# Graph layers on one core: layer 3's one-hots in two buffers, group 2 scattered, packed data moved as bf16 parts

## The chip, the core and the metric

The kernel runs on one core of a Trainium2 chip. Its engines are PE (TensorE, matrix products), DVE (VectorE), ACT (ScalarE), POOL (GpSimd, which issues the indirect DMAs here) and SP (SyncE, which issues plain DMAs). They run side by side and wait for each other only through semaphores. The metric is the device time of one execution in microseconds (us); lower is better, and the median of several runs counts.

## The reference

A graph of 4096 nodes with 128 features is given by a dense 0/1 matrix `adj` of 4096x4096 with about four neighbours in a row. Four layers follow each other, each of them x = layernorm(x + layer(x)):

```
x = _layernorm(x + _L0_gnn_ref(adj, x, L0_gnn_attn))   # attention over the neighbours, scores from x
x = _layernorm(x + _L1_gnn_ref(x, adj))                # maximum over the neighbours (0 if none)
x = _layernorm(x + _L2_gnn_ref(x, adj))                # the same again
x = _layernorm(x + _L3_gnn_ref(x, adj, W, a))          # attention over h = x @ W

e = leaky_relu(s_src[:, None] + s_dst[None, :], 0.2)
e = where(adj > 0, e, NEG); out = softmax(e, axis=1) @ h
```

Layer 0 and layer 3 take a softmax of the neighbours' scores and sum the neighbours' rows with it. A row without neighbours gets the mean over all rows.

## The kernel before

**Reading the matrix.** The 64 MB of `adj` come in 32 tiles (t = 0 to 31). ACT turns a tile to bf16, PE folds it with powers of two (`fold`), and DVE searches the folded row for its largest keys (`search`), from which the neighbours' numbers are decoded.

**Groups.** The rows are four groups (g = 0 to 3) of eight tiles. Within a group PE sorts the rows by their number of neighbours (`places`, `permute`), so that chunk c of the eight needs only DEPTH[c] slots (7, 6, 5, 4, 4, 3, 3, 2 from c = 7 down to 0, 34 in all). What does not fit is spilled: eleven pieces of neighbour lists (`SPILL`) are packed into two further slots by PE, with shifted identities as weights (`into_packs`, `lane_map`). A group's data is gathered by POOL, one indirect DMA for each slot of 128 rows, 36 for a group and layer (`gather`, L613), in all four layers.

**An attention layer** (0 and 3) does for each group: `unpack_dst` on PE spreads the packed rows' scores back to the rows they belong to (L892, eleven matmuls of one column); `scores` on DVE adds, applies the leaky relu and subtracts the maximum; ACT takes the exponential; `weigh` on DVE divides by the sum; PE packs the weights of the spilled entries (L877, eleven matmuls of one column); the rows are scaled by their weights, by DVE in layer 0 (L1356) and by ACT in layer 3 (L780); `sums` on PE adds the scaled rows with the identity (L914) and the packed rows with `to_row` (L924), all fp32. Group 3 is done in two parts: chunks 3 to 7, and chunks 0 to 2 as "late".

**The way back.** The sums are in sorted order. In layer 0 `turn_back` brings them home with one-hot matrices on three bf16 parts (L947). In layer 3 DVE writes the one-hots of a group (`turn_rows3`, sixteen operations, L1294), PE multiplies with them (`bring_home`, L1042, 64 matmuls) and ACT copies the result, which SP stores. The one-hots of all groups share one buffer, `sel_mem`. Group 3 is not turned: POOL scatters its rows with eight indirect DMAs (L649).

**What sets the order.** Each engine runs one list written by hand. In the reading phase the lists are the tables `DVE_AFTER`, `PE_AFTER` and `ACT_AFTER`: after tile t the named steps of a group (`score1` is the scores of group 1). In layer 3 the order stands in the loops at the end of each engine's part. A wait for `misc_read` guards a shared PSUM bank of small results. An instruction's name such as `big<-table,index` in the rows is output<-inputs.

Of the kernel before, what the change touches and what calls it, by code (L numbers as in the profile page):

```python
# [14 lines left out]
P = 128  # L15
# [57 lines left out]
def spill_chunk(k):  # L73

    return GT - 1 - served(k)
# [65 lines left out]

def gnn_kernel(nc, x, adj, attn, w, a3, out):
    with ExitStack() as ctx:
# [30 lines left out]
        turn3 = [sel_mem[:, j, :].rearrange("p (c r) -> p c r", c=GT) for j in range(HALVES)]  # L174
# [24 lines left out]
        ident = shifts[:, P:2 * P]  # L199
        ones = sb("ones", [P, P], F32)  # L200
# [16 lines left out]
        held = scratch[:, 1, 0:GT * SLOTS].bitcast(F32).rearrange("p (t s) -> p t s", t=GT)  # L217
        below = scratch[:, 4, 0:CLASSES * GT].bitcast(F32).rearrange("p (l t) -> p l t", l=CLASSES)
# [35 lines left out]
        pack_w = sb("pack_w", [P, NPACK], F32)  # L254
        best_dst = sb("best_dst", [P, 2], F32)
# [26 lines left out]
        d_own = sb("d_own", [P, F], F32)  # L282
# [11 lines left out]
        ps_pack = banks[6][:, 156:156 + NPACK]  # L294
        ps_perm = banks[6][:, 160:160 + GT * DATA].rearrange("p (c d) -> p c d", c=GT)
        ps_totals = [banks[4], banks[5]]
        ps_src = banks[7][:, 32:32 + LONES]
        ps_lone = banks[7][0:LONES, 64:64 + C_ONE + 1]


        def ps_dst(layer):
            return banks[6 if layer else 7][:, 0:NSPILL]

        def ps_wp(layer):
            return banks[6 if layer else 7][:, 16:16 + NPACK]

        def ps_total(c, n=1):
            at = AT[c]
            return ps_totals[at // 4][:, (at % 4) * F:(at % 4 + n) * F]
# [47 lines left out]
        perm_read = sem("perm_read")  # L357
        pack_placed = sem("pack_placed")
# [14 lines left out]
        late_weights = sem("late_weights")  # L373
# [31 lines left out]
        home_copied = sem("home_copied")  # L405
        out_written = sem("out_written")
# [61 lines left out]
        def _(sp):  # L468
# [16 lines left out]
            with sp.If(big_degree == 0):  # L485
# [12 lines left out]
                for g in range(G - 1):  # L498
                    for j in range(HALVES):
                        t0 = g * GT + j * HT  # L500
                        sp.wait_ge(home_copied, g * HALVES + j + 1)
                        sp.dma_start(out_rows[:, t0:t0 + HT, :], ranked[:, t0:t0 + HT, 0:F]).then_inc(out_written, 16)
                sp.wait_ge(out_written, 16 * (G - 1) * HALVES)
# [38 lines left out]
        def _(pool):  # L542
# [97 lines left out]
            with pool.If(big_degree == 0):  # L640
# [6 lines left out]
                def scatter(c):  # L647
                    s = (G - 1) * GT + c
                    pool.indirect_dma_start(out=out, out_offset=bass.IndirectOffsetOnAxis(ap=out_index[:, c:c + 1], axis=0),  # L649
                                            in_=record[:, s, 0:F], in_offset=None).then_inc(out_scattered, 16)  # L650
# [4 lines left out]
                pool.wait_ge(normed_dve, dve_norms(3, G - 1))  # L655
# [1020 lines left out]
```

## Time and profile before

| | us |
|---|---|
| median of 3 runs | 999.1 |
| lowest and highest | 997.22, 1005.57 |
| the profiled execution's own time | 1006.06 |
| its span | 1004.3 |
| PE busy in the span | 532.7 |
| DVE busy | 470.0 |
| ACT busy | 258.5 |
| POOL busy | 580.8 |

The profile is of one execution, and its span is what the rows are counted in. PE is TensorE's matmuls, PEld its weight loads. An fp32 matmul shows as two records. The granted clock is a share of 2.4 GHz, so that 0.50 is 1.2 GHz; its mean over the span is 0.71. Layer 0 lasts to 382 us, with the reading of the matrix in it. Layer 3's gathers are issued from 772 us on.

### The profile page before, as it was taken

How to read it: one execution, taken by the hardware profiler on the slowest of the kernel's cores; microseconds unless marked ns; L12 is line 12 of the kernel's file. 1: busy time of each engine (PE TensorE's matmuls, PEld its weight loads, DVE VectorE, ACT ScalarE, POOL GpSimd, SP SyncE). 2: the span in 40 equal slices, each digit the busy share in tenths (PEclk: the TensorE clock that was granted, in tenths of full speed). 3: DMA queues.
4: the chain of work that ended last, by engine and by line, in shares of the span. 5: the costliest groups of instructions: out<-in, count | busy, mean ns of one | idle time of the engine just before them, and what ended most of it. 6: DMA issues, size and time to landing. Idle time of an engine off the chain costs nothing.

```text
span 1004.3 us, 10750 instructions
## 1 busy us (share of the span) xinstructions
PE 532.7 (53%) x3895; PEld 465.3 (46%) x3908; DVE 470.0 (47%) x1518; ACT 258.5 (26%) x410; POOL 580.8 (58%) x662
## 2 busy tenths in 40 slices
PE   1547699879668973416345203322216134587692
PEld 0114368668667873416345202221216134587692
DVE  5348672982881435465666506153352016153621
ACT  4757662652020121000000001010102032414151
POOL 4104777275175004777777477777773777777602
PEclk9878979959758796859576655555556557596877
DMA  9999997852032002232333222222221222232301
GB/s 361 413 420 419 404 390 248 323 147 47 8 68 45 11 12 51 53 74 54 74 58 70 53 52 65 61 67 61 72 53 48 53 54 53 54 77 54 67 5 41
DMA packets 36985, 119.05 MB, mean 119 GB/s; under 512 B 10680, under 2 KB 22720, under 8 KB 32576
## 3 DMA queue, kind: packets, MB, share of 16 engines
q1 hardware_dynamic: 17664, 79.29, 20.0%
q0 software_dynamic: 18688, 38.83, 18.1%
q8 instruction: 33, 0.54, 0.2%
q10 hardware_dynamic: 576, 0.20, 0.1%
q14 instruction: 24, 0.20, 0.1%
HBM read 107.67 MB, written 10.60 MB: 118 GB/s over the span
## 4 chain that ended last, share of the span: by engine, by line
POOL 34%; PE 29%; issue 13%; DVE 11%; DMA 9%; ACT 2%; SPq 0%; ACTq 0%; DVEq 0%; POOLq 0%
POOL big L613 20%; POOL work L613 13%; DMA work<-in_adj_dram 7%; PE bank L914 7%; PE bank L1042 4%; PE bank L877 4%; PE bank L947 3%; PE bank L977 3%; PE bank L842 2%; DVE sel_mem L1294 2%; PE bank L924 2%; PE bank L892 2%; ACT work L706 1%; DVE sel_mem L1214 1%; DVE moments L1410 1%
## 5 line engine op out<-in xcount | busy, mean ns | idle before, releaser
L613 POOL DMA_INDIRECT big<-table,index x348 | 340.0, 977 | 221.7 <-issue 104.6
L613 POOL DMA_INDIRECT work<-table,index x212 | 200.9, 948 | 64.6 <-issue 64.6
L706 ACT ACTIVATE work<-work 128x4096 bf16<-128x4096 uint32 x32 | 115.7, 3614 | 75.2 <-PE bank L842 41.7
L1009 PE MATMUL bank<-ranked,sel_mem 128*128 128x128 f32 x512 | 67.2, 300 | 96.0 <-DVE sel_mem L1464 96.0
L1009 PEld LDWEIGHTS bank<-ranked,sel_mem 128*128 128x128 f32 x512 | 66.4, 216 | 97.0 <-DVE sel_mem L1464 97.0
L691 ACT ACTIVATE deviation<-variance 128x5 f32<-128x5 f32 (+2 forms) x32 | 6.5, 204 | 406.0 <-DVE variance L1415 406.0
L842 PE MATMUL bank<-work,fold_w 128*128 128x512 bf16 x243 | 74.4, 458 | 1.2 <-issue 0.7
L877 PE MATMUL bank<-score,shifts 128*128 128x1 f32 x176 | 38.4, 350 | 66.6 <-DVE score L1344 66.6
L877 PEld LDWEIGHTS bank<-score,shifts 128*128 128x128 f32 x176 | 38.1, 329 | 67.5 <-DVE score L1344 67.1
L914 PE MATMUL bank<-big,shifts 128*128 128x128 f32 (+1 forms) x324 | 62.2, 368 | 0.0
L1474 DVE TENSOR_REDUCE big<-big 128x128 f32<-128x896 f32 (+5 forms) x24 | 31.2, 1299 | 62.3 <-DMA big<-table,index 61.9
L914 PEld LDWEIGHTS bank<-big,shifts 128*128 128x128 f32 x324 | 57.8, 255 | 1.9
L1474 DVE TENSOR_REDUCE work<-work 128x128 f32<-128x896 f32 (+5 forms) x24 | 31.2, 1301 | 50.2 <-DMA work<-table,index 49.8
L947 PE MATMUL bank<-big,sel_mem 128*128 128x128 bf16 x768 | 47.5, 228 | 11.2 <-issue 8.4
L947 PEld LDWEIGHTS bank<-big,sel_mem 128*128 128x128 bf16 x768 | 46.9, 103 | 12.2 <-issue 11.7
L613 POOL DMA_INDIRECT big<-table,pack_index x12 | 11.7, 971 | 69.7 <-DMA table<-ranked 66.3
L998 PE MATMUL bank<-big,to_row 128*128 128x128 f32 x88 | 14.8, 342 | 63.0 <-DMA big<-table,index 63.0
L1144 DVE MAX8 found<-bank 128x8 f32<-128x128 f32 x128 | 28.3, 282 | 42.1 <-PE bank L842 42.0
L842 PEld LDWEIGHTS bank<-work,fold_w 128*128 128x128 bf16 x256 | 28.9, 113 | 38.6 <-issue 20.6
L892 PE MATMUL bank<-big,to_row 128*128 128x1 f32 x132 | 25.6, 326 | 36.3 <-DMA big<-table,index 23.0
L1022 PE MATMUL bank<-shifts,ranked 128*128 128x128 f32 x32 | 8.9, 435 | 65.8 <-ACT ranked L698 52.5
L998 PEld LDWEIGHTS bank<-big,to_row 128*128 128x128 f32 x88 | 14.0, 253 | 63.6 <-issue 43.9
(221 smaller groups left out, 1004.3 us busy)
## 6 DMA issues: line engine op xcount, KB each, us to landing
work<-in_adj_dram SPq DMA_DIRECT2D x32, 2048.0 KB, 11.9
big<-table,index POOLq DMA_INDIRECT x348, 2.6
work<-table,index POOLq DMA_INDIRECT x212, 2.6
table<-record SPq DMA_DIRECT2D x1, 2112.0 KB, 17.1
table<-ranked SPq DMA_DIRECT2D x8, 258.0 KB, 4.5
sel_mem<-in_x_dram SPq DMA_DIRECT2D x1, 2048.0 KB, 9.2
out_dram<-ranked SPq DMA_DIRECT2D x6, 256.0 KB, 3.2
table<-work SPq DMA_DIRECT2D x4, 325.0 KB, 2.4
```

The lines of the kernel that those rows point to most:

```text
L613: pool.indirect_dma_start(out=got[:, slot, :], out_offset=None, in_=table, in_offset=bass.IndirectOffsetOnAxis(ap=ap, axis=0)).then_inc(la ...
L706: nc.scalar.activation(mask_buf[t % 2], adj_buf[t % 3].bitcast(U32), ACT.Copy, accum_out=row_sum[:, t:t + 1]).then_inc(masked, 1)
L842: last = mm(ps_fold[t % 2][:, :], fold_w[:, k, :], mask_buf[t % 2][:, k * FOLDED:(k + 1) * FOLDED], start=False, stop=(k == FOLDS - 1))
L877: last = mm(to[:, b:b + 1], lane_map(i), column(SPILL[i][0]), start=(i == inside[0]), stop=(i == inside[-1]))
L892: last = mm(ps_dst(layer)[:, i:i + 1], to_row[:, i, :], got[:, PACK_SLOT + b, C_SDST:C_SDST + 1], start=True, stop=True)
L914: last = mm(ps_total(first, n), ident[:, :], rows[:, :, k, :], start=(opens and k == 0), stop=(closes and k == depth - 1))
L947: last = mm(ps_nat[j][:, i * F:(i + 1) * F], turn(g)[:, c, row:row + P], parts[:, part, AT[c], :], start=(c == GT - 1 and i == 0 and part ...
L977: last = mm(ps_lone, lone_w[:, s, :], record[:, s, 0:C_ONE + 1], start=(s == 0), stop=(s == T - 1))
L998: last = mm(ps_spill(i), to_row[:, i, :], got[:, PACK_SLOT + b, 0:F], start=True, stop=True)
L1009: last = mm(ps_own(c)[:, 0, :], sel32[:, t, c * P:(c + 1) * P], ranked[:, g * GT + t, 0:F], start=(t == 0), stop=(t == GT - 1))
L1042: last = mm(ps_nat[j][:, i * F:(i + 1) * F], turn3[j][:, c, i * P:(i + 1) * P], record[:, g * GT + c, 0:F], start=(c == 0), stop=(c == GT ...
L1474: return V.tensor_reduce(totals(got, first, end), rows.rearrange("p c k f -> p c f k"), AX.X, ALU.max)
```

## The change

1. **Packed data as bf16 parts.** The packed lists (numbers up to 127 and 63, exact in bf16) go as two bf16 parts, and the packed scores and the spilled weights are split by DVE into three bf16 parts each (`split3`, five dependent operations). PE moves them with bf16 shift matrices (`shifts_bf`, copied by ACT) as matmuls of 2 or 3 columns instead of one, and DVE adds the parts. `unpack_dst` so waits for DVE's split. The weights' block stands inside `sums` now, behind its first two runs.
2. **One-hots in two buffers.** Group 1's go to `big`, where the gathered rows of groups 0 and 1 lay.
3. **Group 2 scattered, group 3 turned.** `TURNED = [0, 1, 3]`. DVE writes the one-hots of group 3 right behind those of group 1. PE turns group 3 home in two pieces at the end, DVE copies the last half of it.
4. **Group 1's turn home moved** ahead of group 2's sums on PE.
5. **Group 3's rows** are scaled by DVE instead of ACT, its late scores come ahead of the addition of its totals, and its late sums have a bank of their own.

The diff, cut to its core:

```diff
+TURNED = [0, 1, 3]
+SCATTERED = 2
...
-        turn3 = [sel_mem[:, j, :].rearrange("p (c r) -> p c r", c=GT) for j in range(HALVES)]
+        def turn3(g, j):
+            return (big[:, j * GT * HALF:(j + 1) * GT * HALF] if g == 1 else sel_mem[:, j, :]).rearrange("p (c r) -> p c r", c=GT)
...
-                pool.wait_ge(normed_act, act_norms(3, G - 1))
-                for c in range(CUT, GT):
-                    scatter(c)
...
+                pool.wait_ge(normed_act, act_norms(3, SCATTERED))
+                pool.wait_ge(normed_dve, dve_norms(3, SCATTERED))
+                for c in range(GT):
                     pool.indirect_dma_start(out=out, out_offset=bass.IndirectOffsetOnAxis(ap=out_index[:, c:c + 1], axis=0),
...
+                    nc.scalar.copy(shifts_bf[:, :], shifts[:, :]).then_inc(shifts_copied, 1)
...
                 for g in range(G):
                     exponential(G + 1 + g)
-                    scale_rows(G + 1 + g)
+                    if g < G - 1:
+                        scale_rows(G + 1 + g)
+                    else:
+                        exponential(2 * G + 1)
                     normalise(3, g, 0, CUT, GT)
...
+            def pack_weights(layer, g):
+                a = (layer // 3) * G + g
+                pe.wait_ge(spill_split, a + 1)
+                misc_free()
                 for b in range(NPACK):
                     inside = [i for i in range(NSPILL) if SPILL[i][2] == b]
                     for i in inside:
-                        last = mm(to[:, b:b + 1], lane_map(i), column(SPILL[i][0]), start=(i == inside[0]), stop=(i == inside[-1]))
+                        last = mm(ps_wp(layer)[:, 3 * b:3 * b + 3], lane_map_bf(i), w_parts[:, i, :], start=(i == inside[0]), stop=(i == inside[-1]))
...
-            def unpack_dst(layer, g, width):
-                if layer:
-                    pe.wait_ge(gathered_p[g], p_landed(layer))
-                else:
-                    pe.wait_ge(gathered_a[g], a_landed(0))
+            def unpack_dst(layer, g):
+                pe.wait_ge(dst_split, (layer // 3) * G + g + 1)
                 misc_free()
+                for i, (_, size, b, start) in enumerate(SPILL):
+                    d = P - size - start
+                    last = mm(ps_dst(layer)[:, 3 * i:3 * i + 3], shifts_bf[:, P - d:2 * P - d], dst_parts[:, b, :], start=True, stop=True)
...
                     for i, (first, end) in enumerate(runs(lo, hi)):
+                        if hi == GT and i == 2:
+                            pack_weights(layer, g)
...
                 for g in range(G):
-                    unpack_dst(3, g, W3)
+                    unpack_dst(3, g)
+                    if g == 2:
+                        bring_home(1, range(HALVES), 0, GT)
                     sums(G + 1 + g, W3)
-                    if g:
...
-                        bring_home(g - 1)
+                    if g == 1:
+                        bring_home(0, range(HALVES), 0, GT)
                 sums(2 * G + 1, W3)
+                bring_home(2, range(HALVES), CUT, GT)
+                bring_home(2, range(HALVES), 0, CUT)
...
+                if hi == GT:
+                    split3(dst_parts, got[:, PACK_SLOT:PACK_SLOT + NPACK, C_SDST], [dst_left[:, i, :] for i in range(2)]).then_inc(dst_split, 1)
...
                     dve.wait_ge(dst_unpacked, a + 1)
+                    read(V.tensor_reduce(dst_sum[:, :], ps_dst(layer).rearrange("p (i s) -> p i s", s=3), AX.X, ALU.add))
...
-                if layer == 0:
-                    for first, end in runs(lo, hi):
+                if layer and g < G - 1:
+                    spill_weights()
+                else:
+                    for i, (first, end) in enumerate(runs(lo, hi)):
+                        if hi == GT and i == 2:
+                            spill_weights()
...
                     weigh(b, W3)
+                    if g == G - 1:
+                        scores(b + 1, W3)
+                        weigh(b + 1, W3)
                     add_totals(b)
                     normalise(3, g, 0, CUT, GT)
...
-                    if g < G - 1:
+                    if g < 2:
                         turn_rows3(g)
+                    if g == 1:
+                        turn_rows3(G - 1)
+                t0 = (G - 1) * GT + HT
+                dve.wait_ge(home, len(TURNED) * HALVES)
+                V.tensor_copy(ranked[:, t0:t0 + HT, 0:F], ps_nat[1][:, :].rearrange("p (t f) -> p t f", t=HT)).then_inc(last_home_copied, 1)
```

On PE in layer 3, from group 0's turn home on (L892 and L920 unpack scores, L877 and L899 pack weights, L914 and L944 are the sums, L924 and L954 those of packed rows, L1042 and L1078 turn home), before:

```order
L1042 MATMUL bank<-record,sel_mem 128x128 x64
L892 MATMUL bank<-work,to_row 128x1 x11
L877 MATMUL bank<-score,shifts 128x1 x11
L914 MATMUL bank<-work,shifts 128x128 x18
L914 MATMUL bank<-work,shifts 128x256 x4
L924 MATMUL bank<-work,to_row 128x128 x11
L914 MATMUL bank<-work,shifts 128x256 x3
L914 MATMUL bank<-work,shifts 128x128 x2
L1042 MATMUL bank<-record,sel_mem 128x128 x64
```

and now:

```order
L1078 MATMUL bank<-record,sel_mem 128x128 x64
L920 MATMUL bank<-dst_parts,shifts_bf 128x3 x11
L1078 MATMUL bank<-record,big 128x128 x64
L944 MATMUL bank<-work,shifts 128x128 x13
L899 MATMUL bank<-w_parts,shifts_bf 128x3 x11
L944 MATMUL bank<-work,shifts 128x128 x5
L944 MATMUL bank<-work,shifts 128x256 x4
L954 MATMUL bank<-work,to_row 128x128 x11
L944 MATMUL bank<-work,shifts 128x256 x3
L944 MATMUL bank<-work,shifts 128x128 x2
```

Group 1's turn home (with one-hots in `big`) went from behind group 2's sums to ahead of them, but stands behind group 2's unpacking; the packing of weights went into the sums.

On DVE in layer 3, between group 1's normalisation and group 2's scores (L1294 and L1335 write one-hots, L1321 and L1364 are the first additions of the scores), before:

```order
L1428 TENSOR_SCALAR record<-record,norm_scale,norm_shift 128x128 [waits shift_ready]
L1428 TENSOR_SCALAR record<-record,norm_scale,norm_shift 128x128 x2
L1294 TENSOR_SCALAR sel_mem<-bank,row_id 128x512 [waits home]
L1294 TENSOR_SCALAR sel_mem<-bank,row_id 128x512 x15
L1321 TENSOR_TENSOR logit<-work 128x7 [waits gathered_b2,gathered_a2,gathered_p2]
```

and now:

```order
L1484 TENSOR_SCALAR record<-record,norm_scale,norm_shift 128x128 [waits shift_ready]
L1484 TENSOR_SCALAR record<-record,norm_scale,norm_shift 128x128 x2
L1335 TENSOR_SCALAR big<-bank,row_id 128x512 x16
L1335 TENSOR_SCALAR sel_mem<-bank,row_id 128x512 [waits home]
L1335 TENSOR_SCALAR sel_mem<-bank,row_id 128x512 x15
L1162 CAST dst_parts<-work 128x2 [waits gathered_b2,gathered_a2,gathered_p2]
L1163 TENSOR_TENSOR dst_left<-work,dst_parts 128x2 [waits dve_step]
L1164 CAST dst_parts<-dst_left 128x2 [waits dve_step]
L1165 TENSOR_TENSOR dst_left<-dst_left,dst_parts 128x2 [waits dve_step]
L1166 CAST dst_parts<-dst_left 128x2 [waits dve_step]
L1364 TENSOR_TENSOR logit<-work 128x7
```

There are 32 one-hot operations where 16 were, the first 16 without a wait for PE, and the split of the packed scores ahead of the scores.

## Rows read from the trace of the kernel before

**Rows 1.** The page's chain of waits: shares by engine, then by line.

```profile
POOL 34%; PE 29%; issue 13%; DVE 11%; DMA 9%; ACT 2%; SPq 0%; ACTq 0%; DVEq 0%; POOLq 0%
POOL big L613 20%; POOL work L613 13%; DMA work<-in_adj_dram 7%; PE bank L914 7%; PE bank L1042 4%; PE bank L877 4%; PE bank L947 3%; PE bank L977 3%; PE bank L842 2%; DVE sel_mem L1294 2%; PE bank L924 2%; PE bank L892 2%; ACT work L706 1%
```

**Rows 2.** Timeline of POOL, layer 3: start, us, engine, line, operation, tiles, count.

```profile
948.33 0.95 POOL L613 DMA_INDIRECT work<-table,index  x1 [0.31 <-issue]
...
993.77 0.97 POOL L649 DMA_INDIRECT out_dram<-record,out_index  x1 [0.31 <-issue]
```

**Rows 3.** The DMA view, 840 to 1005: issues, KB each, median us to landing.

```profile
out_dram<-ranked SPq DMA_DIRECT2D x6, 256.0 KB, 3.2
...
out_dram<-record,out_index POOLq DMA_INDIRECT x8, 2.3
```

**Rows 4.** Timeline of PE, layer 0.

```profile
151.76 7.71 PE L914 MATMUL bank<-big,shifts 128*128 128x128 f32 x44
...
206.75 4.82 PE L892 MATMUL bank<-big,to_row 128*128 128x1 f32 x22 [6.35 <-DVE side L1266]
...
215.22 4.69 PE L877 MATMUL bank<-scratch,shifts 128*128 128x1 f32 x22
...
224.47 8.85 PE L914 MATMUL bank<-big,shifts 128*128 128x128 f32 x44
...
268.62 2.21 PE L864 MATMUL bank<-data,sel_mem 128*128 128x38 bf16 x64 [4.75 <-DVE sel_mem L1214]
...
321.38 13.09 PE L947 MATMUL bank<-big,sel_mem 128*128 128x128 bf16 x192 [4.67 <-issue]
...
343.74 8.94 PE L914 MATMUL bank<-big,shifts 128*128 128x128 f32 x44
```

**Rows 5.** Timeline of DVE, layer 0.

```profile
28.31 0.38 DVE L1123 CAST data<-record 128x32 bf16<-128x32 f32 x1
...
29.50 0.23 DVE L1127 CAST data<-rest 128x32 bf16<-128x32 f32 x1
...
141.15 0.54 DVE L1321 TENSOR_TENSOR logit<-big,src 128x7 f32<-128x7 f32 x6 [4.28 <-DMA big<-table,index]
...
212.52 0.53 DVE L1321 TENSOR_TENSOR logit<-big,src 128x7 f32<-128x7 f32 x6
...
215.99 5.03 DVE L1356 TENSOR_TENSOR big<-big,score 128x896 f32<-128x896 f32 x6
...
344.45 0.68 DVE L1435 TENSOR_TENSOR ranked<-bank,record 128x512 f32<-128x512 f32 x1
```

**Rows 6.** Windows of PE: stretch, length, busy, clock, DMA share, GB/s.

```profile
222.00:224.00 2.00, 2.00 (x11) 0.50 0.31 68
232.00:234.00 2.00, 2.00 (x15) 1.00 0.29 68
900.00:902.00 2.00, 0.00 (x0) 0.50 0.58 126
```

**Rows 7.** Timeline of PE, layer 3.

```profile
865.24 4.86 PE L877 MATMUL bank<-score,shifts 128*128 128x1 f32 x22 [20.03 <-DVE score L1344]
...
882.66 14.46 PE L1042 MATMUL bank<-record,sel_mem 128*128 128x128 f32 x128
```

**Rows 8.** Timeline of DVE, layer 3.

```profile
862.00 0.60 DVE L1321 TENSOR_TENSOR logit<-big,work 128x7 f32<-128x7 f32 x6 [7.55 <-DMA big<-table,index]
...
889.78 0.86 DVE L1428 TENSOR_SCALAR record<-record,norm_scale,norm_shift 128x128 f32<-128x128 f32 x3
897.15 10.62 DVE L1294 TENSOR_SCALAR sel_mem<-bank,row_id 128x512 f32<-128x512 f32 x16 [6.52 <-PE bank L1042]
```

**Rows 9.** Timeline of ACT, end of layer 0 and layer 3.

```profile
350.11 1.65 ACT L698 ACTIVATE ranked<-ranked,norm_shift,norm_scale 128x128 f32<-128x128 f32 x4 [0.44 <-DVE norm_shift L1422]
355.17 0.75 ACT L681 CAST big<-bank 128x384 bf16<-128x384 f32 x2 [3.41 <-PE bank L924]
...
865.22 10.03 ACT L780 ACTIVATE big<-big,score 128x128 f32<-128x128 f32 x34 [0.92 <-DVE score L1344]
```

More of the change, by code:

```diff
@@ L645, in _ @@
                         gather(layer, g, table, width)
[L647 to L648 removed]
+                pool.wait_ge(normed_act, act_norms(3, SCATTERED))
+                pool.wait_ge(normed_dve, dve_norms(3, SCATTERED))
+                for c in range(GT):
                     pool.indirect_dma_start(out=out, out_offset=bass.IndirectOffsetOnAxis(ap=out_index[:, c:c + 1], axis=0),
[L650 to L657 removed]
+                                            in_=record[:, SCATTERED * GT + c, 0:F], in_offset=None).then_inc(out_scattered, 16)
                 pool.wait_ge(out_scattered, 16 * GT)
@@ L760, in _, with bring_home @@
                         last.then_inc(h_copied, 1)
-                def bring_home(g):
-                    for j in range(HALVES):
+                def bring_home(i):
+                    g = TURNED[i]
+                    for j in range(1 if g == G - 1 else HALVES):
                         t0 = g * GT + j * HT
-                        act.wait_ge(home, g * HALVES + j + 1)
+                        act.wait_ge(home, i * HALVES + j + 1)
                         nc.scalar.copy(ranked[:, t0:t0 + HT, 0:F], ps_nat[j][:, :].rearrange("p (t f) -> p t f", t=HT)).then_inc(home_copied, 1)
@@ L911, in add_runs @@
                         opens = (first, end) in (runs(lo, hi)[0], (3, 5)) if lo else whole is None
-                        closes = lo == 0 and ((first, end) != (0, 1) or layer > 0)
+                        late = layer > 0 and hi_all < GT
+                        if late:
+                            opens = first == 1
+                        closes = lo == 0 and (first == 0 and layer > 0 or first == 1 and not late)
                         for k in range(depth):
-                            last = mm(ps_total(first, n), ident[:, :], rows[:, :, k, :], start=(opens and k == 0), stop=(closes and k == depth - 1))
+                            last = mm(ps_total(first, n, late), ident[:, :], rows[:, :, k, :], start=(opens and k == 0), stop=(closes and k == depth - 1))
                     return last
@@ L1137, in own_scores @@
                 V.tensor_copy(told[:, :], record[:, 0, C_SSRC:C_SSRC + 1]).then_inc(scores_made, 1)
-                split3(data[:, :, D_S:D_S + 3], record[:, :, C_SSRC], [rest[:, i, :] for i in range(2)])
+                do(split3(data[:, :, D_S:D_S + 3], record[:, :, C_SSRC], [rest[:, i, :] for i in range(2)]))
             def search(t):
@@ L1289, in turn_rows3 @@
             def turn_rows3(g):
-                if g:
-                    dve.wait_ge(home, g * HALVES)
+                if g == G - 1:
+                    dve.wait_ge(home, HALVES)
                 for j in range(HALVES):
                     for c in range(GT):
-                        last = V.tensor_scalar(turn3[j][:, c, :], ps_iota, row_id[:, j, g, c:c + 1], None, ALU.is_equal)
+                        last = V.tensor_scalar(turn3(g, j)[:, c, :], ps_iota, row_id[:, j, g, c:c + 1], None, ALU.is_equal)
                 last.then_inc(turn3_made, 1)
@@ L1344, in weigh @@
                 last = V.tensor_tensor(z, z, bc(stat[:, 2, lo:hi], [P, hi - lo, SLOTS], 2), ALU.mult)
-                if layer and hi < GT:
-                    last.then_inc(late_weights, 1)
-                elif hi == GT:
+                if hi == GT:
                     last.then_inc(weights_made, 1)
@@ L1358, in weigh @@
                     dve.wait_ge(pack_weighted, a + 1)
-                    read(V.tensor_copy(pack_w[:, :], ps_wp(layer)))
+                    read(V.tensor_reduce(pack_w[:, :], ps_wp(layer).rearrange("p (b s) -> p b s", s=3), AX.X, ALU.add))
                     rows = got[:, PACK_SLOT:PACK_SLOT + NPACK, 0:F]
```

138 lines of the change are left out of this document (81 added, 57 removed).

## The prediction

> **What bounds the kernel now.** I read the chain of waits first [rows 1]: 34% of it is POOL, nearly all gathers (L613), and 29% is PE, so two engines take turns. The POOL timeline ends its gathers at 948.3 and its scatters at 993.8 [rows 2]. From the end of layer 0 (382 us) to 948.3 only the tables' writes hold POOL, and the change touches nothing there. So what layer 0 gains goes straight through the middle, and layer 3 counts only by what comes after its gathers.
>
> In layer 0 the PE timeline [rows 4] is to be read for group 1: unpacking the packed scores takes 4.82 us at 206.75 and packing the lists 4.69, a block for the weights follows that is as long (4.86 in layer 3 [rows 7]), each 22 records of one column, and only at 224.47 the sums start. The DVE timeline [rows 5] shows who waits: scores ready to begin at 212.52, first scaling at 215.99, long before PE gets to them.
>
> In layer 3 [rows 7, 8] group 1's gathers land at 862.00, the weights' block runs at 865.24, the sums end at 882.66, where PE turns the group before home for 14.46 us, and DVE, idle 6.52 us for that, writes new one-hots from 897.15 for 10.62 us. This cycle repeats for groups 2 and 3.
>
> **The price of the new pieces.** In place of the fp32 blocks of one column stand eleven bf16 matmuls of 2 or 3 columns. None like it is in the trace. From below: 64 bf16 matmuls of 38 columns take 2.21 us with a low clock [rows 4], 0.4 for eleven. From above: 192 of 128 columns take 13.09 us, 0.068 each over both clock levels [rows 4], at the low one at most 0.1, so 1.0. With 0.2 for filling and the semaphore: 0.6 to 1.2. Both rows have the same 128-column bf16 weights and neither the new width, so I take the middle, 0.9.
> A split into three bf16 parts is shown on 128x32: first step 28.31, last ended 29.73, 1.42 us [rows 5]. On 128x2 and 128x11 its five dependent steps are a little shorter; I take 1.2 (1.0 to 1.42), and 1.6 with the three copies ahead of the weights' one. The sum of the parts adds 0.25.
> The copy of the shift matrices on ACT and the two more operations on the packed lists lie where ACT waits for the adjacency and DVE for PE: nothing; without that cover half a microsecond each.
>
> **Layer 0.** The unpacking now starts after DVE's split, so PE, which used to run ahead, waits for DVE, and with it the fold queued behind.
> - Group 0: DVE waits for its gathers until 141.15 [rows 5]. Split 1.2, block 0.9: PE starts the next fold at 143.25, 5 us late; then fold 3.2, lists 0.9, fold 3.0, sums at 150.4 against 151.76 [rows 4], with the weights' block of 0.9 inside them: -0.5.
> - Group 1: from 212.52 split 1.2 and block 0.9 to 214.6, fold 3.9, lists 0.9: sums from 219.4. DVE's first scaled run is there at 215.99 plus 1.9 for the round trip plus 1.05: 218.9, so PE is last. 224.47 less 219.4 is 5.1; less the block inside, -4.2.
> - Group 2: the round trip costs what the old block cost; the sums start one scaled run (1.05) behind the weights and not 4.86: with the block inside -2.8.
> - Group 3: unpacking after the turn back -1.3; sums from 339.0 instead of 343.74 [rows 4], so PE is 3.9 earlier at their end. But DVE now also splits weights (1.6) and waits for the packing until 345, so the normalisation of group 2 starts at 345.7, not 344.45 [rows 5], and ACT ends it at 353.0, not 351.76 [rows 9]. ACT's first copy of the totals, at 355.17 before [rows 9], starts there: -2.2. ACT is what is late next.
> Sum for layer 0: **-9.7**. The gathers of group 3 land well before DVE asks for them.
>
> **Layer 3**, in the frame of the old trace, since the gathers pin it. Group 1 lands at 862.00; the round trip adds 1.85 to the scores. ACT scales the rows, 34 in 10.03 us [rows 9]; PE can start only behind seven of them and then keeps ACT's pace, so of the block's 4.86 nearly all goes there and in the round trip: totals at 882.0 instead of 882.7. Normalised (to 890.6 before [rows 8], 7.8) 889.8. The second buffer: one-hots of group 1 at once, 10.6 us, to 900.4, beside the turn home of group 0 (until 896.3). The wait of 6.5 is gone. But the last group's one-hots follow, to 911.1, and group 2's scores, gathered by 906, wait behind them. PE has group 2's unpacking queued ahead of group 1's turn home, so it stands from 896.3 to 912.3 and its clock falls, as it does at 900 to 902 [rows 6]. Turn home 14.3 and 2.3 for the low start: 913.2 to 929.8. Sums of group 2, all scaled, at the full clock 10.5: 940.3, 12.4 later than before (927.9). It pays back later: no turn home stands ahead of the last sums. Normalised 948.1; group 3's weights 952.8, first run scaled 953.85, sums 965.05, normalised by ACT 970.4. Its turn home of 128 records 14.3, and 1.7 if the clock dips in the gap: 986.4. Copy 0.8, store 3.2 [rows 3]: **990.4**. The scatter of group 2 goes behind the last gather, hidden: ready at 948.1. Before: last scatter at 993.77, landed 2.3 to 3.3 later [rows 2, 3], 996.1 to 997. So **-6.2**.
>
> **Sum**: -15.9. The profiled execution took 1006.06 us, so 990.2; it stands 7 us above the median of the runs. From the median of 999.1 it is **983**.
>
> **What the clock does.** In group 1 of layer 0 the granted clock was 0.50 (1.2 GHz) at 222 to 224, 7 us into the one-column blocks, and 1.00 (2.4 GHz) at 232 to 234, behind 8 us of sums [rows 6]. So I let the low stretch begin with the sums as it did, wherever they start.
> The Trainium skill, TensorE: Matmul & The Clock Gate, Part 1, says that activity releases the throttle. By that the blocks, now gone, were warming the clock for the sums, which would run low for longer; the trace does not agree in group 1.
>
> **Rivals.**
> - **The blocks did bring the clock up.** Then each of three sums of layer 0 and the last of layer 3 stays low 4.8 us longer, and half of it is lost: 4 times 2.4, 9.6. Net -6.3: 993. Against it: rows 6. Chance 0.13.
> - **Layer 0 gives next to nothing**: the round trips over DVE (four of 2.35) and ACT's order take it and only the tail stays, 993. For it: group 0 and the end of group 3. Against: groups 1 and 2. Chance 0.13.
> - **The clock stays up**: no one-column block between fold and sums. In groups 0 and 1 the sums' 44 records then take 5.7 instead of 7.71 and 8.85 [rows 4], 5.2 less, the folds ahead 1.7 less each, and twelve blocks at 0.6 give 3.6: 12.2 more. Net -28: 971. Chance 0.12.
> - **The clock stays down (slower).** PE stands idle where the blocks were (200 to 213 and 896 to 912). If the turns home and sums behind such gaps run at the low clock to their end, each turn home costs 14 more, less the 2 counted, and a sum 10 at most. In layer 3: 24 and 10, +34; less 16, +18: 1017. It decides from 16 us on, one turn home and half a sum. Against it: after 20 us of rest the turn home at 882.66 ran at 0.11 a record, the full clock [rows 7]. Chance 0.06.
>
> **Chances and range.** The forecast (976 to 989) has 0.56. This kernel's runs spread over 8.4 us, so about 1%, 10 us, is what a measurement can tell from no change. Faster by over 1% (below 989.1): most of the forecast, the third rival, a little of the first two: 0.70. Within 1%: 0.23. Slower: 0.07. The range goes to 970 for the third rival and blocks at their lower bound, and to 995 for the first two with the spread of the median.
>
> **What would show it.** Right: eleven-matmul blocks under 1.2 us; sums of layer 0's group 1 about 5 us behind the unpacking, not 13; layer 1's first gather some 10 us earlier; in layer 3 32 one-hots in a row with no wait for PE, PE idle ahead of group 2's unpacking, an end by SP's store and not by a scatter. Wrong: blocks over 1.5 us, a clock at 0.50 through whole sums, or a new wait on POOL in layers 1 to 3.

## The result, and the profile after

| | us |
|---|---|
| before, median of 4 runs | 1000.87 |
| changed, median of 4 runs | 973.98 (971.96 to 977.58) |
| ratio | 0.9733, 95% interval 0.968 to 0.9786 |
| predicted | 983.0, range 970 to 995 |

Faster, as forecast, and by 9 us more than forecast. The changed kernel ran once more beside later experiments: 973.83, ratio 0.9717 (0.9684 to 0.975).

The profiled execution took 973.68 us, span 972.0. In the chain of waits of the changed kernel the share of PE, 29% before [rows 1], is down to 22%, that of POOL up:

```profile
POOL 38%; PE 22%; issue 16%; DVE 14%; DMA 8%; ACT 2%; SPq 0%; ACTq 0%; DVEq 0%; POOLq 0%
```

The POOL timeline (start, duration, engine, line, output<-input) answers [rows 2]: layer 1's first gather (it was at 386.56), the last gather, and the last scatter, which now lies far from the end:

```profile
365.83 0.94 POOL L638 DMA_INDIRECT big<-table,pack_index  x1 [57.48 <-DMA table<-ranked]
...
928.63 0.94 POOL L638 DMA_INDIRECT work<-table,index  x1 [0.30 <-issue]
...
939.98 0.96 POOL L675 DMA_INDIRECT out_dram<-record,out_index  x1 [0.30 <-issue]
```

Between the first and the last of these gathers lie 562.8 us, and 561.8 before: the middle is POOL's and did not move. So the difference splits in two: 20.7 us ahead of it, 12.6 us behind the last gather (56.0 us then, 43.4 now).

PE in layer 0 (same columns; in brackets the idle time before and what ended it) answers [rows 4]:

```profile
142.77 3.59 PE L861 MATMUL bank<-work,fold_w 128*128 128x512 bf16 x8
146.19 0.45 PE L910 MATMUL bank<-scratch,shifts_bf 128*128 128x2 bf16 x11
...
148.43 3.06 PE L944 MATMUL bank<-big,shifts 128*128 128x128 f32 x26
151.61 3.09 PE L944 MATMUL bank<-big,shifts 128*128 128x128 f32 x18
...
209.44 0.46 PE L920 MATMUL bank<-dst_parts,shifts_bf 128*128 128x3 bf16 x11 [14.17 <-DVE dst_parts L1166]
...
214.45 3.15 PE L944 MATMUL bank<-big,shifts 128*128 128x128 f32 x26 [0.42 <-DVE big L1412]
...
279.52 4.67 PE L944 MATMUL bank<-big,shifts 128*128 128x128 f32 x26 [4.22 <-DVE big L1412]
...
303.89 12.17 PE L977 MATMUL bank<-big,sel_mem 128*128 128x128 bf16 x192 [4.67 <-issue]
...
320.23 4.77 PE L944 MATMUL bank<-big,shifts 128*128 128x128 f32 x26 [3.92 <-DVE big L1412]
...
336.70 8.78 PE L977 MATMUL bank<-big,sel_mem 128*128 128x128 bf16 x120 [6.04 <-issue]
```

The blocks take 0.42 to 0.48 us. The sums of groups 0 and 1 open with 26 records in 3.06 and 3.15 us, 0.12 each: full clock. Those of groups 2 and 3, behind a gap of 4 us, open with 4.67 and 4.77.

PE in layer 3, then DVE and SP there, answer [rows 7, 8]:

```profile
891.13 0.45 PE L920 MATMUL bank<-dst_parts,shifts_bf 128*128 128x3 bf16 x11 [15.70 <-DVE dst_parts L1166]
891.44 17.25 PE L1078 MATMUL bank<-record,big 128*128 128x128 f32 x128
908.53 3.07 PE L944 MATMUL bank<-work,shifts 128*128 128x128 f32 x26
...
932.32 5.89 PE L944 MATMUL bank<-work,shifts 128*128 128x128 f32 x26 [3.92 <-DVE work L1412]
...
949.40 17.27 PE L1078 MATMUL bank<-record,sel_mem 128*128 128x128 f32 x128 [3.80 <-issue]
```

```profile
868.81 10.62 DVE L1335 TENSOR_SCALAR big<-bank,row_id 128x512 f32<-128x512 f32 x16
879.35 10.62 DVE L1335 TENSOR_SCALAR sel_mem<-bank,row_id 128x512 f32<-128x512 f32 x16
...
966.72 0.69 DVE L1632 COPY ranked<-bank 128x512 f32<-128x512 f32 x1 [15.75 <-PE bank L1078]
```

```profile
964.65 3.16 SPq L527 DMA_DIRECT2D out_dram<-ranked  x2
```

32 one-hots in a row wait for nobody, PE stands 15.70 us ahead of group 2's unpacking, and the last thing issued is SP's store.

### The profile page after: what moved, and what is told of

Same layout as the page of the kernel before. It is cut to its first block, busy times and chain, and to the rows that moved or that the text cites. A ratio compares the mean times of both kernels' runs of the same rounds, so it can differ in the third digit from the quotient of the medians.

```text
span 972.0 us, 10391 instructions
## 1 busy us (share of the span) xinstructions
PE 456.5 (47%) x3676; PEld 388.8 (40%) x3688; DVE 496.4 (51%) x1645; ACT 245.4 (25%) x374; POOL 581.8 (60%) x662
## 3 DMA queue, kind: packets, MB, share of 16 engines
q1 hardware_dynamic: 17664, 79.29, 20.7%
## 4 chain that ended last, share of the span: by engine, by line
POOL 38%; PE 22%; issue 16%; DVE 14%; DMA 8%; ACT 2%; SPq 0%; ACTq 0%; DVEq 0%; POOLq 0%
POOL big L638 25%; POOL work L638 14%; PE bank L944 6%; DMA work<-in_adj_dram 5%; PE bank L977 4%; PE bank L1078 4%; PE bank L1007 2%; PE bank L861 2%; PE bank L954 2%; DMA big<-table,index 1%; DVE big L1335 1%; DVE sel_mem L1335 1%; DVE sel_mem L1253 1%; DVE moments L1466 1%; DVE sel_mem L1327 1%
## 5 line engine op out<-in xcount | busy, mean ns | idle before, releaser
L944 PE MATMUL bank<-big,shifts 128*128 128x128 f32 (+1 forms) x324 | 56.3, 337 | 19.1 <-ACT big L798 10.6
L920 PE MATMUL bank<-dst_parts,shifts_bf 128*128 128x3 bf16 x88 | 3.6, 167 | 129.5 <-DVE dst_parts L1166 129.5
L944 PEld LDWEIGHTS bank<-big,shifts 128*128 128x128 f32 x324 | 50.7, 223 | 21.4 <-issue 19.4
L920 PEld LDWEIGHTS bank<-dst_parts,shifts_bf 128*128 128x128 bf16 x88 | 3.0, 104 | 130.5 <-DVE dst_parts L1166 87.9
L977 PEld LDWEIGHTS bank<-big,sel_mem 128*128 128x128 bf16 x768 | 47.9, 104 | 14.5 <-issue 14.1
L1028 PE MATMUL bank<-big,to_row 128*128 128x128 f32 x88 | 16.8, 374 | 62.8 <-DMA big<-table,index 62.8
L1028 PEld LDWEIGHTS bank<-big,to_row 128*128 128x128 f32 x88 | 16.1, 285 | 63.5 <-issue 44.6
L859 PE MATMUL bank<-iota,first_row 128*128 128x512 f16 x32 | 14.2, 442 | 50.4 <-ACT work L725 22.4
```

Source lines behind the costliest of these rows:

```text
L944: last = mm(ps_total(first, n, late), ident[:, :], rows[:, :, k, :], start=(opens and k == 0), stop=(closes and k == depth - 1))
L977: last = mm(ps_nat[j][:, i * F:(i + 1) * F], turn(g)[:, c, row:row + P], parts[:, part, AT[c], :], start=(c == GT - 1 and i == 0 and part ...
L1028: last = mm(ps_spill(i), to_row[:, i, :], got[:, PACK_SLOT + b, 0:F], start=True, stop=True)
```

## The experiments

Twelve runs followed the result, of nine new kernels and repeats of three. The stages of the profiled execution of each, read off the POOL timeline and the span (us):

| kernel | first gather of layer 1 | last gather to end | median | ratio to before (95%) |
|---|---|---|---|---|
| before | 386.6 | 56.0 | 1000 to 1002 | 1 |
| changed | 365.8 | 43.4 | 974.0 | 0.9733 (0.9680-0.9786) |
| after_again | 367.9 | 42.4 | 973.8 | 0.9717 (0.9684-0.9750) |
| parts_only | 368.5 | 54.0 | 986.4 | 0.9865 (0.9824-0.9906) |
| order_only | 379.7 | 38.4 | 982.8 | 0.9832 (0.9792-0.9871) |
| scatter_last | 365.8 | 48.9 | 979.4 | 0.9808 (0.9761-0.9856) |
| home_first | 370.8 | 38.5 | 967.3 | 0.9667 (0.9623-0.9711) |
| home_first_again | 369.2 | 34.0 | 967.1 | 0.9671 (0.9639-0.9702) |
| one_column_block | 374.3 | 41.5 | 977.9 | 0.9766 (0.9737-0.9795) |
| wide_block | 376.5 | 41.4 | 980.4 | 0.9783 (0.9761-0.9804) |
| home_fill3 | 369.6 | 31.0 | 967.8 | 0.9655 (0.9636-0.9674) |
| home_fill3_again | 367.3 | 31.9 | 964.4 | 0.9632 (0.9600-0.9664) |
| home_fill_all | 363.6 | 32.4 | 960.5 | 0.9592 (0.9572-0.9612) |
| home_fill_more | 361.4 | 32.4 | 957.1 | 0.9563 (0.9531-0.9595) |

The runs were made on three chips: parts_only, order_only, scatter_last and home_first on one; the one-column and wide blocks, home_fill3 and home_fill_all on a second; the runs named "again" and home_fill_more on a third. Each has its own runs of the kernel before beside it, so between chips the ratios are the safer measure.

### One half of the change at a time

parts_only keeps item 1 and puts layer 3's order, its one buffer, ACT's scaling and the scatter of group 3 back:

```diff
-TURNED = [0, 1, 3]
-SCATTERED = 2
+TURNED = [0, 1, 2]
+SCATTERED = 3
...
-            return (big[:, ...] if g == 1 else sel_mem[:, j, :])...
+            return sel_mem[:, j, :]...
```

> The changed kernel with the bf16 parts alone: order of layer 3, its one buffer of one-hots, ACT's scaling and the scatter of the last group as in the kernel before. Theory A (the middle 20 us come from layer 0's blocks and its clock, the end from the order): layer 1's first gather at 366 (+-1.5) as in the changed kernel, not 386.6; from the last gather to the end 51 to 56 us (before 56.0, changed 43.4), since only the blocks on layer 3's path go; the execution 981 to 985, ratio to before 0.977 to 0.982. Theory B (layer 0 gives only the 9.7 us of the prediction, the rest came with something in the order): first gather at 376 or later, ratio 0.985 or more.

order_only keeps items 2 to 5 and moves the packed data in fp32 as before:

```diff
-                pe.wait_ge(dst_split, (layer // 3) * G + g + 1)
+                pe.wait_ge(gathered_p[g], p_landed(layer))      # layer 0: gathered_a
...
-                    last = mm(ps_dst(layer)[:, 3*i:3*i+3], shifts_bf[...], dst_parts[:, b, :], ...)
+                    last = mm(ps_dst(layer)[:, i:i+1], to_row[:, i, :], got[:, PACK_SLOT + b, C_SDST:C_SDST+1], ...)
```

> The changed kernel with the packed data moved in fp32 one-column blocks as before: second buffer, group 2 scattered, turn back of group 1 ahead, DVE scaling the last group. Theory A: layer 1's first gather stays at 386 (+-1.5), the tail from the last gather to the end is 47 to 51 us (43.4 and one or two blocks of 4.8 on the path, less the slow start they hide), the execution 997 to 1001, ratio 0.990 to 0.996. Theory B (as above): first gather earlier by 5 us or more, ratio under 0.985.

**Measured**: by theory A both missed their ratios, on opposite sides. The parts alone give 14.1 us of the median and not 18 to 23, the order alone 17.7 and not 4 to 10. Theory B had both ratios (0.985 or more, under 0.985) and order_only's earlier first gather, but not that of parts_only, which it put at 376 or later and which came at 368.5. Two things follow.

The 20.7 us of the two profiles in layer 0 are too many. order_only has before's instructions on PE there, and its first gather is at 379.7. By its PE timeline it comes to the unpacking of group 1 at nearly the same time as [rows 4] (206.44, and 206.75 before), and parts from it here, in the same two blocks that took 4.69 and 4.83 us in the profiled execution of before:

```profile
214.38 2.51 PE L896 MATMUL bank<-scratch,shifts 128*128 128x1 f32 x22
216.76 4.41 PE L896 MATMUL bank<-score,shifts 128*128 128x1 f32 x22
```

A block of eleven fp32 matmuls is 2.5 us at full clock and 4.8 at half, and which it gets differs from execution to execution. The profiled execution of before lay 5 to 7 us above the medians, and 386.6 against 379.7 says that most of it is in layer 0; the eight traces of the new parts without additions in layer 0 end it at 365.8 to 370.8. The size of layer 0's part is better taken from the medians: parts_only gives 14.1, 2.0 of them behind the last gather by the traces, so some 12. That agrees with order_only's 379.7 less the 368.1 that the eight traces have on average.

And the halves add up to 31.8 us, while together they gave 26.9. order_only's stretch behind the last gather is 38.4 us, shorter than the changed kernel's 43.4 although it still has the fp32 blocks. The next experiment but one explains it.

### A scatter as the last thing that is issued

```diff
                 for c in range(GT):
+                    if c == GT - 1:
+                        pool.wait_ge(home, len(TURNED) * HALVES)
                     pool.indirect_dma_start(out=out, ...
```

> The changed kernel, but the last of the eight scatters of group 2 waits until the last turn home is complete. Theory A (a program whose last DMA is issued by POOL closes about 6 us later than one whose last DMA is SP's: before, 9.6 us from the end of the last scatter's issue to the span's end, changed 1.7 to 2 from the last store's landing): the scatter is issued at 966.8 to 967.8 and the span ends at 977 to 978, +5 to +6 us, ratio to before 0.978 to 0.980. Theory B (the tail's gain was all order; a scatter lands as a store does): span end 972 to 973.5, +0 to +1.5, ratio 0.973 to 0.975.

**Measured**: +5.4 us in the medians, 979.4 against 974.0; the intervals of the two ratios overlap, and the traces are the stronger evidence. The end of it, SP and POOL of this kernel, span 975.2:

```profile
961.40 3.16 SPq L527 DMA_DIRECT2D out_dram<-ranked  x2
```

```profile
963.71 0.97 POOL L677 DMA_INDIRECT out_dram<-record,out_index  x1 [26.92 <-PE bank L1080]
```

The scatter's issue ends at 964.68 and the span 10.5 us later. SP's last store was issued at the same time here, to 964.56. In the changed kernel the last store's issue ends at 967.81 and the span 4.2 us later; in all eleven traces that end with SP's store it is 2.6 to 4.4. Before, it was 9.6 us from the last scatter (994.74), and 9.6 in parts_only. The effect is that of theory A, though all of it lies some 3 us earlier than expected; what fills the 5 to 8 us more no row shows, and it stays open.

### The turn home ahead of the unpacking

In the changed kernel `unpack_dst` of group 2 waits for DVE's split, which stands behind 32 one-hots, and the turn home of group 1, ready since the first 16 of them, is queued behind it on PE. In fp32 the unpacking waits for its gathers alone, which is why order_only did not pay this.

```diff
                 for g in range(G):
-                    unpack_dst(3, g)
                     if g == 2:
                         bring_home(1, range(HALVES), 0, GT)
+                    unpack_dst(3, g)
                     sums(G + 1 + g, W3)
```

> The changed kernel with group 1's turn home ahead of group 2's unpacking on PE (it stood behind it, and behind 32 one-hots on DVE, idle 15.7 us). Theory A (group 2's chain is late, group 3's scores wait for it: 926.66 on DVE against gathers that land at about 924): the turn home starts at 879.4 and not 891.4, sums of group 2 end at 914.5 and not 919.0, group 3's scores then wait for their gathers and start at 924 to 924.5, all behind them moves along: -2.3 us, ratio to before 0.970 to 0.972. Theory B (the last group is bound by its gathers already): 0 to -0.5.

> The turn home of group 1 first, once more. Theory A (group 3's chain waited for group 2's): -4 to -6 us against the changed kernel on the same chip. Theory B (the first comparison, on another chip than the fillers', was luck): under -2 us.

**Measured**: 967.27 and 967.08, on the chip of after_again 6.7 us less than it, more than twice what the first expectation gave and a little more than the second did. Against before home_first gains 33.3 us: with this loss gone, the whole gives at least what the halves add up to (31.8). PE of home_first, whose last gather is at 932.90, 4.3 later than in the changed kernel's trace:

```profile
884.61 16.80 PE L1078 MATMUL bank<-record,big 128*128 128x128 f32 x128 [4.14 <-DVE big L1335]
901.25 0.42 PE L920 MATMUL bank<-dst_parts,shifts_bf 128*128 128x3 bf16 x11
906.95 4.52 PE L944 MATMUL bank<-work,shifts 128*128 128x128 f32 x26 [5.28 <-ACT work L798]
```

Counted from the last gather, the turn home starts 11.1 us earlier (48.3 ahead of it, and 37.2 before), and group 3's unpacking 4.7 earlier (5.4 ahead, and 0.7). The expectation let group 3's scores wait for their gathers at 924 to 924.5, 4.1 to 4.6 ahead of the last gather at 928.63. There was more room: in home_first the scores start at 927.40, 5.5 ahead of the last gather, and wait for no DMA, and in order_only, where they do wait for one, they start 7.8 ahead of it (935.44 and 943.22).

### What runs ahead of the sums, and the clock

Two kernels put a block of their own on PE ahead of the sums of groups 0 and 1 of layer 0:

```diff
+                for i in range(NSPILL):                     # one_column_block
+                    mm(banks[7][:, 300:301], to_row[:, i, :], ones[:, 0:1], start=True, stop=True)
...
+                for i in range(45):                         # wide_block, rhs: 250 bf16 columns of a constant
+                    mm(banks[7][:, 260:510], ones_bf[:, :], ..., start=True, stop=True)
```

> The changed kernel with one extra block of eleven fp32 matmuls of one column (22 records, as the old blocks) on PE ahead of the sums of groups 0 and 1 of layer 0, into columns that nobody reads; it opens where the clock is at 1.00 in group 0. Theory A (one-column blocks let the clock fall or keep it down, and the bf16 parts gain by that too): the block takes 2.5 us in group 0, behind it the 26 first records of the sums take 4.5 to 5.9 us and not 3.06; group 0's sums end 4.0 to 5.5 later than in the changed kernel, more than the block's own 2.5; layer 1's first gather moves from 365.8 to 370 or later. Theory B (the clock is a matter of the moment of the run, not of what runs before the sums): the 26 records stay at 3.06 to 3.15 in group 0, which they were in all runs of the new parts, and only the block's own time is added.

> The same place, but the extra block is 45 bf16 matmuls of 250 columns, about 4.7 us at full clock. Theory A: the clock stays at 1.00 behind it, 26 records in 3.06 in group 0 and in group 1 too (where some runs of the new parts showed 4.8 to 5.3 and others 3.15); only the block's own time is added. Theory B (any 5 us more of work ahead of the sums shifts them into the low stretch): sums as slow as behind the one-column block.

**Measured**, group 0: the one-column block took 2.51 us and the 26 records behind it 3.15, behind the wide one 3.07. Here one block did not bring a full clock down, as theory B had it. It can: the clock fell from 1.00 to 0.50 in the midst of PE's work in group 0 of before, during the fold behind the block of 141.88, and in order_only behind the block of 148.98. The block of before, then busy time of PE and granted clock (window, us, PE busy and records, clock, DMA share, GB/s) in before and in order_only:

```profile
141.88 2.51 PE L877 MATMUL bank<-scratch,shifts 128*128 128x1 f32 x22
```

```profile
142.00:144.00 2.00, 2.00 (x21) 1.00 1.00 393
144.00:146.00 2.00, 1.95 (x10) 0.78 1.00 399
146.00:148.00 2.00, 2.00 (x9) 0.50 1.01 405
```

```profile
150.00:152.00 2.00, 2.00 (x20) 1.00 0.98 399
152.00:154.00 2.00, 2.00 (x14) 0.60 0.95 363
154.00:156.00 2.00, 2.00 (x12) 0.55 0.99 360
```

order_only shows it once more in group 1, at 217.2, within the second of the two blocks shown in the section on the halves (216.76, 4.41 us). In steps of 1 us from 120 to 380 and from 790 to 960 us, every fall in the twelve traces with the new parts lies in or just behind a gap of PE.

Group 1, where PE has stood still and the clock is at 0.50, in the same view: first before, then one_column_block, then wide_block:

```profile
206.00:208.00 2.00, 1.25 (x6) 0.50 0.94 225
214.00:216.00 2.00, 2.00 (x9) 0.50 0.31 68
222.00:224.00 2.00, 2.00 (x11) 0.50 0.31 68
230.00:232.00 2.00, 2.00 (x15) 0.88 0.17 42
```

```profile
210.00:212.00 2.00, 0.61 (x12) 0.50 0.20 44
214.00:216.00 2.00, 2.00 (x16) 0.50 0.30 63
218.00:220.00 2.00, 2.00 (x11) 0.50 0.16 38
222.00:224.00 2.00, 2.00 (x12) 0.54 0.21 46
224.00:226.00 2.00, 2.00 (x29) 1.00 0.23 55
```

```profile
214.00:216.00 2.00, 1.07 (x13) 0.50 0.32 68
216.00:218.00 2.00, 2.00 (x6) 0.50 0.17 34
218.00:220.00 2.00, 2.00 (x20) 0.68 0.34 72
220.00:222.00 2.00, 2.00 (x21) 1.00 0.15 34
```

PE begins at 206.8, 211.4 and 214.9 and is busy from then on in all three. With three one-column blocks and a fold ahead of the sums the clock rises at about 230.5, 24 us later (6 us into the sums, [rows 6]); with one block at about 223.8, 12.4 later. In wide_block it rises at about 219.3, 4.3 later, and the wide block itself starts only at 219.38: what ran until then was the fold and the lists, as in the changed kernel. So wide_block shows that a clock that is up stays up through wide work; it does not show that the block brought it up.

The rest is theory B's "moment of the run". In the ten traces of the new parts with nothing added there, the same instructions brought the clock up 4.3 to 5.0 us behind PE's start in five and 8.5 to 9.6 in the other five. Accordingly group 1 opened with 26 records in 3.14 or 3.15 in five and in 4.8 to 5.3 in five; group 0 with 3.06 in all ten. The 12.4 and 24 us lie beyond these, one trace each; order_only, with one block at the start, has 7.4 and falls back. That one-column matmuls keep PE busy without keeping the clock up is shown by the three falls, each at such a block. That they delay a rise is likely, but not shown as well.

### Fillers in PE's gaps

If wide work brings the clock up and a gap lets it fall, constant matmuls in the gaps should pay. home_fill3 is home_first with eight of them ahead of the last group's sums and ahead of the last turn home; home_fill_all has them in layer 0 too; home_fill_more lengthens those:

```diff
+            def filler(bank, n):
+                for _ in range(n):
+                    mm(banks[bank][:, :], ones_bf[:, :], <fold_w, 512 columns>, start=True, stop=True)
...
+                    if g == G - 1:
+                        filler(1, 8)
                     sums(G + 1 + g, W3)
...
                 sums(2 * G + 1, W3)
+                filler(1, 8)
                 bring_home(2, range(HALVES), CUT, GT)
```

> The kernel with the turn home first, with two fillers of eight bf16 matmuls of 512 columns on constants, into a bank that nobody reads, in PE's idle gaps ahead of the last group's sums (3.92 us) and of the last turn home (3.80 us). Theory A (both open at half clock because PE stood still ahead of them): 26 records of the sums 3.1 to 3.9 us and not 5.6 to 5.9, the turn home of 128 records 14.5 to 15.3 and not 17.1 to 17.3, together -3.5 to -5 us against the turn home first alone, ratio to before 0.961 to 0.964. Theory B (the fillers are themselves run at half clock and the rise comes as late as before, or DVE's scaling bounds the sums): under -1.5 us in all.

> The two fillers in layer 3, once more. The trace showed the sums at 3.14 and the turn home at 14.53 as expected, but the medians of two chips showed -1.2 +-4.8 and not -5. Theory A (the trace is right): -4 to -6 us against the turn home first on the same chip. Theory B (something at the end gives it back in most executions): under -2 us.

> As the one before, with such fillers also in PE's gaps of layer 0 behind the last fold: ahead of the sums of groups 2 and 3, of the turns back of groups 2 and 3 and of the late turn back. Theory A: sums of group 2 and 3 open with 26 records in 3.1 to 3.9 us (4.6 to 5.9 now), the turn back of group 2 takes 10.9 (12.2 to 12.9 now), the late one 4.2 (5.8 now); some of it is hidden by ACT and DVE, so another -3 to -6 us, ratio 0.955 to 0.961. Theory B: the chain there is ACT's and DVE's, 0 to -1.5 us.

> As the kernel with fillers in both layers, but where the clock was full ahead of a gap of layer 0, the filler now covers nearly all of it (16 matmuls ahead of the turn back of group 2 and the sums of group 3, 24 ahead of the turn back of group 3), since 8 of them ended 2 to 4 us early and the clock fell behind them. Theory A: the turn back of group 2 takes 10.9 us and not 12.5, the sums of group 3 open with 26 records in 3.1 and not 4.7, the turn back of group 3 (120 records) takes 6.8 and not 9.4; 2 to 5 us of it arrive at the end, ratio to before 0.953 to 0.957. Theory B (ACT and DVE are what is late there): the times on PE fall, the end does not, ratio 0.958 to 0.961.

**Measured**, layer 3: PE of home_fill3.

```profile
928.94 3.14 PE L949 MATMUL bank<-work,shifts 128*128 128x128 f32 x26 [0.53 <-DVE work L1420]
...
943.27 14.53 PE L1083 MATMUL bank<-record,sel_mem 128*128 128x128 f32 x128 [2.07 <-issue]
```

Both as theory A has it (5.89 and 17.27 in the changed kernel). The end gained less than either expectation gave (3.5 to 5, then 4 to 6 us): 2.7 on the third chip, between the two theories, and nothing that can be told from zero between the first two comparisons. The trace of home_first_again shows a reason for part of it: its sums and turn home took 4.64 and 16.16 with no filler, so on average there is less to win than the first traces showed.

Layer 0, home_fill_all: 7.2 us less than home_fill3 on the same chip, more than the 3 to 6 expected, but only half of the rows came as theory A had them. The sums of group 2 open with 3.14 and the late turn back takes 4.18 (5.81 in the changed kernel). The turn back of group 2 still takes 12.51, the sums of group 3 open with 4.74, and the turn back of group 3 takes 9.37 us. Some of the 6.0 us between the two profiles' first gathers is the rise in group 1, which came early in this one and late in that of home_fill3.

Layer 0, PE of home_fill_more:

```profile
300.55 3.63 PE L926 MATMUL bank<-fold_w,ones_bf 128*128 128x512 bf16 x16
305.29 10.88 PE L982 MATMUL bank<-big,sel_mem 128*128 128x128 bf16 x192 [1.11 <-issue]
...
320.34 3.14 PE L949 MATMUL bank<-big,shifts 128*128 128x128 f32 x26 [0.44 <-DVE big L1427]
...
335.47 6.86 PE L982 MATMUL bank<-big,sel_mem 128*128 128x128 bf16 x120 [1.15 <-issue]
```

Turn back of group 2 10.88 (12.17 in the changed kernel, and 12.51 behind the shorter filler, which ended 2.84 us before it), sums of group 3 3.14 (4.77), turn back of group 3 6.86 (8.78). The granted clock stays at 1.00 from 284 to 350 us: the fillers here run at full clock themselves and keep it up. It arrives: first gather at 361.4, ratio 0.9563, 7.3 us less than home_fill3_again on the same chip. Of that the longer fillers' own part is about 3 us by the ratios (0.9592 for home_fill_all), whose intervals overlap. With the turn home first this version is 43 us below before, and it is the best that ran.

## Why the prediction was right, and where it was short

**Direction and most of the working held.** The sum had two terms, -9.7 and -6.2. Of the 26.9 us measured in the medians about 12 are layer 0's and the remaining 14 to 15 layer 3's (12.6 and 13.6 by the two traces of the changed kernel). Both terms were too small, so no error hid another.

**Price of the new pieces.** Assumed 0.9 for a block, measured 0.42 to 0.48, at the lower of its two rows (0.4) and below the 0.6 that it made of it; no run shows the 0.2 for filling and the semaphore that it added. The split was taken as 1.2 and took 1.0 (five operations from 841.82 to 842.82). Twelve blocks in layer 0 that cost half as much are some 5 us, though part of it hides behind DVE.

**Layer 0, groups 0 and 1: the failed step is the one on the clock.** The prediction let "the low stretch begin with the sums as it did, wherever they start" and gave the rival "the clock stays up" 0.12. The rival's row came: 44 records in 6.2 us in groups 0 and 1 (3.06 + 3.09, 3.15 + 3.09) and not 7.71 and 8.85. Its price of 12.2 was too high, since group 1 opens low in half of the executions. Groups 2 and 3, on which it put nothing, still open low. The end of group 0's sums moved by 4.8 us and not 0.5, of group 1's by 12.5 against the profiled execution of before, of which 4.9 are that execution's own by order_only's rows.

**Group 3, "ACT is what is late next"**, held back too much: -2.2 was allowed there. The fillers of home_fill_more speed up PE alone and bring layer 1's first gather to 361.4, from 368.1 on the average of the eight traces, so PE was still what the end of layer 0 waited for.

**The rival "the blocks did bring the clock up"** is refuted by the changed kernel's rows and by the experiment: without blocks the clock is up when the sums of groups 0 and 1 open or soon after, and with them it fell in the midst of work. The Trainium skill, TensorE: Matmul & The Clock Gate, Part 1, says that activity releases the throttle. The traces agree for wide work: the first filler of home_fill3 starts at 924.83 at 0.50, and the clock is up at 928.7. For one-column blocks they do not: in group 1 of before the clock stayed at 0.50 through 23.7 us in which PE was busy, 14.3 of them in such blocks, and in group 0 it fell at 145.1.

**Layer 3, the walk was right to 2 us at every step and to half a microsecond at its end.** Its end at 990.4, less the 20.2 us by which the gathers came earlier, is 970.2; the last store of the changed kernel is issued from 967.44 on and lands, at the 3.2 us of [rows 3], at about 970.6. Steps: totals of group 1 861.18 + 20.2 = 881.4 (predicted 882.0), one-hots done 910.2 (911.1), turn home of group 1 911.6 to 928.9 (913.2 to 929.8), sums of group 2 939.2 (940.3), last turn home ends 986.9 (986.4).

**But the term was taken against the wrong end.** The prediction put before's end at the landing of the last scatter, 996 to 997, while its span went on to 1004.3; the profiled execution of the changed kernel stops 1.4 us behind its last landing. The term has to be span against span: 990.4 + 1.4 = 991.8 against 1004.3, -12.5, and -12.6 was measured. scatter_last shows that a scatter at the end costs 5.4 us of it by itself. The rows for it were there: 993.77 [rows 2] and the span of 1004.3.

**PE queue.** The prediction saw that PE "stands from 896.3 to 912.3" ahead of group 2's unpacking, and booked it as paid back later. It was a loss of 6.7 us in the medians, as home_first shows (4.9 and 8.4 behind the last gather in the traces): in group 3 nothing hid it.

**Rivals on the other side** ("layer 0 gives next to nothing", "the clock stays down"): parts_only refutes the first with 12 us. Of the second, its point was right where PE has gaps (turns home 17.25 and 17.27 with 14.46 at full clock), its price was not: the clock did not stay down to their end but was up 5.8 to 6.0 us behind their start (at 897.1 and 955.2), which cost 2.8 us each and not 14.

## What to carry to other kernels

Price the end of a program as the span's end, and look at what kind of DMA comes last: moving a POOL scatter away from the end was worth 5.4 us here, nearly half of what the stretch behind the last gather gained. An operation that used to wait for a transfer alone and now waits for another engine drags along whatever is queued behind it: look at the queue first, then place the edit. And compare stages over several executions before a difference of two profiles is called a gain; here a third of one was the profiled execution's own clock.

## What the hardware showed beyond that

- Busy is not busy for the clock: 22 records of one column occupy PE for 2.5 us at full clock and 4.8 at half, and behind or within such blocks the clock fell from 1.00 to 0.50 three times while PE was busy (before at 145.1, order_only at 152.4 and 217.2).
- When the clock comes up differs for the same instructions: 4.3 to 5.0 us behind PE's start in five traces, 8.5 to 9.6 in five others.
- Matmuls on constants in a gap pay more surely the closer they reach to the work: 8 ended 2.84 us ahead of the turn back and it still took 12.51 us; 16 ended 1.11 ahead and it took 10.88. A filler that ended 2.07 ahead of the last turn home left it at 14.53 us in three traces and at 16.16 in home_fill_more.
- A last DMA of POOL closes the program 10.5 us behind its issue (9.6 in before and in parts_only), one of SP 2.6 to 4.4.
